# Routing of a mixture-of-experts layer: gates turned per sequence, running sums by segments of 128 tokens, index and gather by halves

**Profiler page.** The page is one execution under the profiler, slowest core; times in us unless marked ns, Lnnn a source line. Parts: engine busy times, 40 slices in busy tenths (PEclk is TensorE's granted clock), DMA queues, the critical chain, the costliest instruction groups (busy, mean ns, idle before and its releaser), DMA issues.

```text
span 1436.1 us, 19102 instructions
## 1 busy us (share of the span) xinstructions
PE 1243.0 (87%) x6360; PEld 776.0 (54%) x6360; DVE 856.7 (60%) x1837; ACT 759.3 (53%) x1560; POOL 289.3 (20%) x221
## 2 busy tenths in 40 slices
PE   4798998999899789899999999899998998119996
PEld 3465655566465454455645556455564556107885
DVE  5696397389449636477375754677565772683330
ACT  2794395478349416677276753676366762003231
POOL 4341141143115103200050001400022000001232
PEclk9899999999999899999999999999999999558998
DMA  2721600500240302600063000900018000502562
GB/s 98 140 99 35 99 1 1 114 19 2 55 78 2 119 1 63 114 1 1 0 122 85 1 1 1 184 23 1 1 36 171 1 1 15 176 8 82 151 186 44
DMA packets 73168, 83.71 MB, mean 58 GB/s; under 512 B 7202, under 2 KB 68466, under 8 KB 72692
## 3 DMA queue, kind: packets, MB, share of 16 engines
q1 hardware_dynamic: 69556, 76.19, 22.4%
q0 software_dynamic: 3520, 6.37, 2.1%
HBM read 44.71 MB, written 12.65 MB: 40 GB/s over the span
## 4 chain that ended last, share of the span: by engine, by line
PE 61%; DVE 18%; ACT 9%; issue 7%; POOL 2%; DMA 1%; SPq 0%; ACTq 0%; DVEq 0%; POOLq 0%
PE PS L896 8%; PE PS L362 8%; PE PS L349 6%; DVE ring L684 6%; ACT ring L424 4%; PE PS L844 4%; PE PS L1263 4%; PE PS L850 4%; PE PS L1245 4%; PE PS L558 3%; PE PS L919 3%; PE PS L740 3%; PE PS L570 3%; PE PS L336 2%; PE PS L335 2%
## 5 line engine op out<-in xcount | busy, mean ns | idle before, releaser
L642 ACT ACTIVATE ring<-ring,negmax 128x512 f32<-128x512 f32 x256 | 170.7, 715 | 67.7 <-DVE negmax L684 66.3
L424 ACT ACTIVATE ring<-PS,negmax 128x512 f32<-128x512 f32 x256 | 173.8, 688 | 44.3 <-DVE negmax L457 44.3
L457 DVE TENSOR_REDUCE negmax<-PS 128x1 f32<-128x512 f32 x256 | 164.8, 678 | 45.7 <-PE PS L336 44.8
L720 POOL TENSOR_SCALAR kl_stack<-vals,tscale 128x2048 f32<-128x2048 f32 x64 | 126.7, 1981 | 246.3 <-DVE negmax L684 246.2
L684 DVE CUSTOM_DVE_ANT_0 ring<-PS,kl_stack 128x512 f32<-128x512 f32 x256 | 161.6, 686 | 12.8 <-PE PS L545 11.2
L558 PEld LDWEIGHTS PS<-ident,ring 128*128 128x128 f32 x1024 | 118.4, 145 | 60.7 <-issue 32.5
L349 PE MATMUL PS<-ident,ring 128*128 128x128 f32 x1024 | 137.2, 277 | 15.6 <-ACT w0buf L407 6.9
L558 PE MATMUL PS<-ident,ring 128*128 128x128 f32 x1024 | 141.8, 284 | 9.7 <-ACT ring L642 4.3
L349 PEld LDWEIGHTS PS<-ident,ring 128*128 128x128 f32 x1024 | 113.7, 141 | 63.8 <-issue 25.5
L896 PE MATMUL PS<-wq1buf,hT 128*128 128x512 f32 x256 | 120.7, 600 | 1.0 <-ACT hT L265 1.0
L1002 POOL TENSOR_TENSOR ring<-obuf,ring 128x512 f16<-128x512 f32 x64 | 73.7, 1156 | 147.2 <-ACT ring L960 147.2
(11 more groups left out here) (173 smaller groups left out, 2316.5 us busy)
## 6 DMA issues: line engine op xcount, KB each, us to landing
q_stack<-ring SPq DMA_DIRECT2D x32, 256.0 KB, 5.6
k_stack<-ring SPq DMA_DIRECT2D x32, 256.0 KB, 5.0
kl_stack<-ring SPq DMA_DIRECT2D x32, 256.0 KB, 6.5
q_stack<-qk_parts SPq DMA_DIRECT2D x96, 64.0 KB, 3.2
k_stack<-qk_parts SPq DMA_DIRECT2D x96, 64.0 KB, 3.3
qk_parts<-wq1buf SPq DMA_DIRECT2D x16, 256.0 KB, 2.8
q_stack<-in_L_cond_fc1s SPq DMA_DIRECT2D x4, 1024.0 KB, 5.3
q_stack<-in_L_cond_fc2s SPq DMA_DIRECT2D x4, 1024.0 KB, 8.1
```

Source lines behind the costliest of these rows:

```text
L424: nc.scalar.activation(probs[t % 2][:, q * L:(q + 1) * L], PS[:, q, :], ACT.Exp, bias=negmax[:, t % 2, q:q + 1], scale=1.0, accum_out=rsum ...
L457: nc.vector.tensor_reduce(negmax[:, t % 2, q:q + 1], PS[:, q, :], AX.X, ALU.max, negate=True).then_inc(a.mx, 1)
L642: nc.scalar.activation(p, p, ACT.Exp, bias=negmax[:, n % 2, q:q + 1], scale=-1.0).then_inc(a.ex, 1)
L720: nc.gpsimd.tensor_scalar(bias_ring[:, n % 2 * RB:(n % 2 + 1) * RB], dist, tscale[:, t:t + 1], -1.0, ALU.mult, ALU.mult).then_inc(a.bias, 1)
```

**Timings so far.**

| what | value |
|---|---|
| median of 3 runs | 1438.86 us (1438.53 to 1442.83) |
| profiled execution, own time | 1437.91 us |
| its span | 1436.1 us |
| TensorE (PE) busy | 1243.0 us, 87% of the span |
| VectorE (DVE) busy | 856.7 us, 60% |
| ScalarE (ACT) busy | 759.3 us, 53% |
| chain that ended last, by engine | PE 61%, DVE 18%, ACT 9%, issue 7% |
| ScalarE copy of 128x512 fp32 from PSUM (L942) | 596 ns each |

**Reference program.**

```python
x = x + o @ Wout.T                                  # attention of the second layer
tok = x.reshape(-1, d)                              # 2048 x 256
gate = softmax(tok @ Wgate.T, axis=-1)              # 2048 x 8
k_cap = bs // E                                     # 256
vals, idx = jax.lax.top_k(gate.T, k_cap)            # for each expert its 256 tokens
idx_flat = idx.T.reshape(-1)
w = vals.T
g = _ln(tok[idx_flat], mlp_g, mlp_b).reshape(k_cap, E, d)
y = gelu(jnp.einsum('ked,ehd->keh', g, fc1s) + b1s, approximate=True)
y = jnp.einsum('keh,edh->ked', y, fc2s) + b2s
tok = tok.at[idx_flat].add((y * w[..., None]).reshape(-1, d))
```

**Modification.** Each sequence's gates are repeated over the lanes by `spread_dve` right after they are computed; the turn on TensorE and the copy on ScalarE are put into the second and third step of the next sequence's attention, and only the last sequence's stand in the route. `gate_rep` gets memory of its own. For the last sequence the norm's statistics are taken ahead of the gates and its application after the last repeat; `pick` is loaded before the last gates instead of behind the store of the rows. A second, small turn gives `seg`: partition 16e + n holds expert e's gates of the 128 tokens of tile n. Marks and running sums are taken over these 128 columns; two small matmuls (`lower`, `same`) give each segment the sum of those before it and each expert its total. `taken_n`, which the experts read, is built by repeating the 128 columns 16 times and masking all but the partition's own segment, and `pick` now sums an expert's 16 partitions instead of selecting one. The index is cast, and the gather issued, after each half of the count.

```diff
+        def norm_stats_dve(n, b, src):   # first part of norm_dve, up to veps
+        def norm_apply_dve(n, b, src):   # second part: wait for rstd, then xn
+        def spread_dve(b):
+            nc.vector.wait_ge(g["gate"], b + 1)
+            nc.vector.tensor_copy(spread.rearrange("p (n e l) -> p (n e) l", n=QT, e=E),
+                                  gates[:, b * QT:(b + 1) * QT, :].rearrange("p n e -> p (n e)").unsqueeze(2)
+                                  .broadcast_to([P, QT * E, LANES])).then_inc(ro["spread"], 1)
+        def spread_pe(b, bank):
+            nc.tensor.wait_ge(ro["spread"], b + 1)
+            for q in range(QT):
+                mm = nc.tensor.transpose(PS[:, bank, q * P:(q + 1) * P], spread[:, q * P:(q + 1) * P], ident[:, :])
+            mm.then_inc(ro["gates"], 1)
+        def spread_act(b, bank):
+            nc.scalar.wait_ge(ro["gates"], b + 1)
+            nc.scalar.activation(gate_rep[:, b * L:(b + 1) * L], PS[:, bank, :], ACT.Copy).then_inc(ro["rep"], 1)
...
+                if t == 1 and b > 0:                       # attn1_pe
+                    nc.tensor.wait_ge(a.vs, (b + 1) * 2 * QT)
+                    spread_pe(b - 1, 7)
...
+                if t == 2 and b > 0:                       # attn1_act
+                    spread_act(b - 1, 7)
...
         def route_pe():
-            for n in range(NT):
-                mm = nc.tensor.transpose(PS[:, n // QT, (n % QT) * P:(n % QT + 1) * P],
-                                         above_n[:, n * P:(n + 1) * P], ident[:, :])
+            spread_pe(B - 1, 0)
+            nc.tensor.wait_ge(ro["spread"], B + 1)
+            nc.tensor.transpose(PS[:, 1, 0:P], by_expert, ident[:, :]).then_inc(ro["gates"], 1)
...
+            nc.tensor.wait_ge(ro["marked"], 2)
+            nc.tensor.matmul(PS[:, 6, 0:2], lower, totals[:, :], start=True, stop=True)
+            nc.tensor.matmul(PS[:, 6, 4:6], same[:, :], totals[:, :], start=True, stop=True).then_inc(ro["n"], 1)
...
         def route_dve():
-            v.tensor_copy(above_n.rearrange("p (n e l) -> p (n e) l", n=NT, e=E),
-                          gates[:, :, :].rearrange("p n e -> p (n e)").unsqueeze(2).broadcast_to([P, NT * E, LANES]))\
+            v.tensor_copy(by_expert.rearrange("p (e n) -> p e n", e=E), gates[:, :, :].rearrange("p n e -> p e n"))\
                 .then_inc(ro["spread"], 1)
+            norm_apply_dve(3, B - 1, lambda b, q: xs[:, q, :])
...
-            v.tensor_scalar(above, gate_rep, least, None, ALU.is_gt).then_inc(ro["above"], 1)
-            v.tensor_scalar(level, gate_rep, least, None, ALU.is_equal).then_inc(ro["level"], 1)
-            v.tensor_tensor_scan(above_n, above, above, 0.0, ALU.add, ALU.max).then_inc(ro["above_n"], 1)
-            v.tensor_tensor_scan(level_n, level, level, 0.0, ALU.add, ALU.max).then_inc(ro["level_n"], 1)
+            v.tensor_scalar(above_s, seg, least, None, ALU.is_gt, ALU.add, accum_out=totals[:, 0:1])\
+                .then_inc(ro["marked"], 1)
+            v.tensor_scalar(level_s, seg, least, None, ALU.is_equal, ALU.add, accum_out=totals[:, 1:2])\
+                .then_inc(ro["marked"], 1)
+            v.tensor_tensor_scan(above_c, above_s, above_s, 0.0, ALU.add, ALU.max).then_inc(ro["above_n"], 1)
+            v.tensor_tensor_scan(level_c, level_s, level_s, 0.0, ALU.add, ALU.max).then_inc(ro["level_n"], 1)
+            v.tensor_copy(offs[:, :], PS[:, 6, 0:2]).then_inc(ro["offsets"], 1)
+            v.tensor_scalar(need[:, :], PS[:, 6, 4:5], -1.0, float(CAP), ALU.mult, ALU.add).then_inc(ro["offsets"], 1)
+            v.tensor_scalar(level_m, level_c, offs[:, 1:2], need[:, 0:1], ALU.add, ALU.min).then_inc(ro["level_n"], 1)
-            v.scalar_tensor_tensor(out=taken_n, in0=level_n, scalar=need[:, 0:1], in1=above_n,
-                                   op0=ALU.min, op1=ALU.add).then_inc(ro["taken"], 1)
+            v.scalar_tensor_tensor(out=taken_s, in0=above_c, scalar=offs[:, 0:1], in1=level_m,
+                                   op0=ALU.add, op1=ALU.add).then_inc(ro["above_n"], 1)
+            v.tensor_tensor(taken_n.rearrange("p (l k) -> p l k", l=LANES),
+                            taken_s.unsqueeze(1).broadcast_to([P, LANES, P]),
+                            lanemask[:, :].unsqueeze(2).broadcast_to([P, LANES, P]), ALU.mult).then_inc(ro["taken"], 1)
...
         def index_dve(e, ring_at):
             for h in range(HALVES):
                 v.tensor_scalar((above, level)[h], PS[:, 0:QT, :].rearrange("p a b -> p (a b)"), slot[:, h:h + 1], None,
                                 ALU.is_le, ALU.add, accum_out=idx_f[:, ring_at, h:h + 1]).then_inc(mo["idx_f"], 1)
+                v.wait_ge(mo["idx_f"], e * HALVES + h + 1)
+                v.tensor_copy(idx[:, ring_at, h:h + 1], idx_f[:, ring_at, h:h + 1]).then_inc(mo["idx"], 1)
-        def index_out_dve(e, ring_at):
-            v.tensor_copy(idx[:, ring_at, :], idx_f[:, ring_at, :]).then_inc(mo["idx"], 1)
...
         def gather_pool(e, ring_at):
-            hold(nc.gpsimd, "pool", mo["idx"], e + 1)
             for h in range(HALVES):
+                hold(nc.gpsimd, "pool", mo["idx"], e * HALVES + h + 1)
                 nc.gpsimd.indirect_dma_start(
...
+                else:                                      # SyncE's queue, last sequence
+                    sp.wait_ge(at[1].pv, B * PAIRS * QT)
+                    sp.dma_start(pick_f, t["pick"]).then_inc(ro["consts"], 16)
+                    sp.wait_ge(at[1].xa, B * QT)
+                    sp.dma_start(lower, t["lower"]).then_inc(ro["consts"], 16)
                 gate_sp(b)
-            sp.dma_start(pick_f, t["pick"]).then_inc(ro["consts"], 16)
...
                 dve.wait_ge(at[1].xa, (b + 1) * QT)        # VectorE, after the projection of b + 1
-                gate_max_dve(b)
-                norm_dve(3, b, lambda b, q: xs[:, q, :])
+                if ahead:
+                    gate_max_dve(b)
+                    norm_dve(3, b, lambda b, q: xs[:, q, :])
+                else:
+                    norm_stats_dve(3, b, lambda b, q: xs[:, q, :])
+                    gate_max_dve(b)
                 gate_dve(b)
+                spread_dve(b)
```

More of the change, by code:

```diff
@@ L158, in cond_seq_kernel @@
         ST = 32 // 4
-        gate_rep = ring[:, 0:B * L]
+        gate_rep = sb("gate_rep", [P, B * L])[:, :]
+        spread = obuf[:, 6 * CH:7 * CH]
+        by_expert = ring[:, 0:P]
+        seg, above_s, level_s, above_c, level_c, level_m, taken_s = [ring[:, k * P:(k + 1) * P] for k in range(1, 8)]
         above = ring[:, B * L:3 * B * L // 2].bitcast(bf16)
         level = ring[:, 3 * B * L // 2:2 * B * L].bitcast(bf16)
-        above_n = ring[:, 2 * B * L:3 * B * L]
-        level_n = ring[:, 3 * B * L:4 * B * L]
         taken_n = obuf[:, 0:B * L // 2].bitcast(bf16)
@@ L181, in cond_seq_kernel @@
         same = sb("same", [P, P])
+        lower = wout1[:, 0, 0:P]
+        lanemask = sb("lanemask", [P, LANES])
+        totals = sb("totals", [P, 2])
+        offs = sb("offs", [P, 2])
         slot = sb("slot", [P, HALVES])
@@ L230, in cond_seq_kernel @@
         ln = [Norm("ln_a"), Norm("ln_b"), Norm("ln_c"), Norm("ln_d")]
-        def norm_dve(n, b, src, width_off=0):
+        def norm_stats_dve(n, b, src):
             s = ln[n]
@@ L241, in norm_dve @@
             nc.vector.tensor_scalar(veps[:, :], mv[:, :, 1], EPS, None, ALU.add).then_inc(s.veps, 1)
+        def norm_apply_dve(n, b, src):
+            s = ln[n]
             nc.vector.wait_ge(s.rstd, b + 1)
@@ L245, in norm_dve @@
                                         ALU.subtract, ALU.mult).then_inc(s.xn, 1)
+        def norm_dve(n, b, src):
+            norm_stats_dve(n, b, src)
+            norm_apply_dve(n, b, src)
         def norm_pool(n, b):
@@ L370, in turn_sums @@
                     nc.tensor.wait_ge(a.vs, (b + 1) * 2 * QT)
+                    if b > 0:
+                        nc.tensor.wait_ge(ro["rep"], b)
                 nc.tensor.wait_ge(a.rep, m + 1)
@@ L1100, in cond_seq_kernel @@
         ro = {n: sem("route_" + n) for n in ("b2", "consts", "pick", "spread", "gates", "rep", "cand", "count", "ok", "n", "more",
-                                            "prefix", "above", "level", "need", "above_n", "level_n", "taken")}
-        R_CONSTS = 5 * 16
+                                            "prefix", "marked", "offsets", "above_n", "level_n", "taken")}
+        R_CONSTS = 7 * 16
         def route_pe():
-            nc.tensor.wait_ge(ro["spread"], 1)
-            for n in range(NT):
-                mm = nc.tensor.transpose(PS[:, n // QT, (n % QT) * P:(n % QT + 1) * P],
-                                         above_n[:, n * P:(n + 1) * P], ident[:, :])
-            mm.then_inc(ro["gates"], 1)
+            spread_pe(B - 1, 0)
+            nc.tensor.wait_ge(ro["spread"], B + 1)
+            nc.tensor.transpose(PS[:, 1, 0:P], by_expert, ident[:, :]).then_inc(ro["gates"], 1)
             nc.tensor.wait_ge(ro["consts"], R_CONSTS)
@@ L1115, in route_pe @@
```

(66 more changed lines are left out.)

**Predicted.** The serial chain between the last sequence's attention and the first expert, where TensorE idles, was taken to set the end. Savings of 10.3, 8.9 and 1.1 us (20.3) less 3.5 in the attentions gave net 16.8: 1422 us, range 1417 to 1428.

**After the run.** Faster: a run takes 1.3% less time than it did.

The kernel after takes 1417.97 us (median of 4 runs, 1417.37 to 1422.83) against 1438.69 us of before (4 runs): a ratio of 0.9865, 95% interval 0.9843 to 0.9886, that is 16 to 23 us less. The profiled execution of after was the slowest of its four (1422.83 us, span 1421.0 us).

What follows compares the result with a forecast made beforehand.

Steps and rivals of the forecast that it cites:

- Ahead of the search: From the last logits' maximum to the search: new chain starts the search at 1223.8 instead of 1234.1, 10.3 us saved.
- Behind the search: Marks, scans and sum after the search, mostly over 128 instead of 2048 columns: about 4.9 us left, 8.9 saved.
- The gather: First gather's issue overlaps the second count: about one 1 us issue and its gap freed, less a cast, 1.1 us saved.
- The attentions: Three attentions each take four more transposes, a ScalarE copy, a short VectorE copy: about 1.2 us each, 3.5 us lost.
- The way it could have been slower: Three attentions stall at their second head until VectorE finishes the gates: about 36 us back, 1455 us; chance of slower 0.02.
- A clock that comes back sooner: Rival in the long-sums run: TensorE idles less, clocks higher at first expert; gathered-rows-to-end stretch would grow over 0.5 us; no chance given.

**Why the prediction was right, and where its sum was off.**

The main cause of the measured -20.7 us is the serial chain between the last attention and the first expert, where TensorE has little to do. It became 10.6 us shorter ahead of the search, 8.6 us behind it and 1.3 us at the first gather, and each of three attentions gave back about half a microsecond. The traces add up to 19.6 us outside the first layer; the rest, 1.1 us, is less than the 1.9 us by which medians of the kernel before lie apart here (1438.7 and 1436.8 us). The measured 1417.97 us lies 1.0 us above the lower end of the range of 1417 to 1428; the mechanism held, and most of the distance to the 1422 us forecast is one term, the price of the attentions.

**Ahead of the search: 10.3 us forecast, 10.6 measured.** The forecast put the search right behind VectorE's own chain of gates, norm and cast, with the load of `pick` and the turned gates both ready earlier. That is what the trace after shows: 4.04 us from the maximum of the logits to the search instead of 14.67, with no idle time on VectorE between the last gates and the cast. The margin was small, however: the copy of the last turned gates is over at 1228.80, beside the cast and not under the norm as forecast. In the run with the load alone moved ahead, where the search waited for the copy, it began 0.34 us behind the copy's end; by that, as an estimate, the copy would have allowed it here at 1229.14, against 1229.24 as it was. The two chains now end almost together, so that shortening one of them alone would win next to nothing. No part of the change explains this by itself. With the load put back alone, the stretch was 7.0 us longer (1424.7 us in all); with all turns put back alone, 4.5 us longer (1420.2 us); with the norm put back in one piece, 3.9 us longer (1423.0 us). These sum to 15.4 us, more than the 10.6 that all three gained together. And the load moved ahead alone, in the kernel before, won only 2.2 us, because the copy of the turned gates then set the start. The turns alone and the norm alone were not tried in the kernel before. Chains that run side by side and end at one point have no prices that can be added: the later one counts.

**Behind the search: 8.9 us forecast, 8.6 measured.** Sums over 128 instead of 2048 columns brought the stretch from 13.76 to 5.17 us; with the long sums alone put back it was 13.76 again, and the kernel took 1425.2 us. The forecast's named terms (1.3 us for marks and scans, 0.9 for four small operations, 2.35 for one long pass) add up to 4.55 us, not to the 4.9 it used; the 0.35 between them is not named and is presumably what it left unhidden of the two small matmuls, for which VectorE waited 0.45 us. Marks and scans took 1.28 us. The one pass over 2048 columns that remains, a product of two fp32 operands, was forecast at about 2.35 us and took 2.29. The Trainium skill, page "VectorE: DVE Perf Modes", section "The perf-mode tier table (the rule you actually need)", gives the fp32 `tensor_tensor` its lowest rate, 2293 ns for 2048 elements; the trace agrees.

**The gather: 1.1 us forecast, 1.3 measured.** Each half of the index is now cast, and its gather issued, right after that half's count, so the first issue of 1.06 us lies under the second count. This is read from the traces; no run put it back alone.

**The attentions: 3.5 us forecast, 1.3 to 1.6 measured.** The forecast named, for each of the three attentions that now turn the gates of the sequence before, four transposes on TensorE (0.9 us), a ScalarE copy (0.6 us) and a short VectorE copy, and charged about 1.2 us, without saying what of the 1.5 us and more was hidden. This is the term that was mis-sized, and it makes up most of the difference between the 16.8 us forecast and the 19.6 us that the traces give without the first layer: 2.2 us here (3.5 less 1.3) and 0.6 in the search, at the gather and behind it. Two things went wrong. First, the forecast took a quarter of the 3.63 us that 16 transposes cost in the route (the stretch from the last gates to the first gather), 0.9 us. But in the route TensorE's granted clock is low. A window of the route in the kernel before:

```profile
1220.00:1292.00 72.00, 12.07 (x40) 8.14 (x40) 50.69 (x82) 1.95 (x2) 3.62 (x4) 0.52 0.27 91
```

And in the kernel after, a window of the attentions and one of the route:

```profile
1000.00:1200.00 200.00, 188.95 (x976) 110.01 (x974) 125.17 (x240) 122.85 (x291) 27.16 (x29) 0.99 0.18 38
...
1226.00:1278.00 52.00, 10.78 (x33) 6.72 (x33) 38.38 (x78) 0.77 (x2) 2.02 (x2) 0.51 0.32 113
```

A line gives a stretch, its length, then busy time of TensorE, weight load, VectorE, ScalarE and GpSimd, the granted clock, the share and the GB/s of the DMA. In the attentions the granted clock is 0.99, the 2.4 GHz level; in the route of before, where TensorE is busy for 12.07 of 72 us, it is 0.52, and in that of after, with 10.78 of 52 us, 0.51: close to the 1.2 GHz level. So the four transposes in the last attention of after are followed by the next turn 0.43 us later, half of what was forecast:

```profile
1112.03 0.60 PE L343 MATMUL PS<-ident,obuf 128*128 128x128 f32 x4
1112.46 1.05 PE L377 MATMUL PS<-ident,ring 128*128 128x128 f32 x8
```

The Trainium skill, page "TensorE: Matmul & The Clock Gate", section "What's actually happening", names the two rates, 1.2 and 2.4 GHz, the lower one for a TensorE that is idle or cold; the trace agrees, with 0.51 where TensorE mostly stands idle. Second, TensorE's transposes were charged although TensorE stood waiting at that place in any case: from the attention's first score to the turn that follows it is 4.55 us in before and 4.57 in after, so the four transposes cost 0.02 us. VectorE's short copy is over at 1100.6 there, and VectorE's next instruction starts at 1108.6, so the copy costs nothing either. What counted was ScalarE's copy one step later: it stands ahead of the copy of turned probabilities on which TensorE waits. TensorE's wait there is 0.79 us in before and 1.27 in after, and with that copy made twice each attention lost another 0.49 us.

**The way it could have been slower** was a stall at the second head until VectorE had finished the gates (1455 us forecast). It did not occur: in the last attention the repeat of the gates ends at 1100.6 and the turn starts at 1112.0.

**A clock that comes back sooner** because TensorE idles for less time could have been a further cause. From the first turn of gathered rows to the end the time fell by 0.55 us, and with the long sums put back, so that TensorE again idles 8.6 us longer, it rose by 0.2 us only. It is no large part. What makes the rest of these 0.55 us stays open; in the traces of the other runs the same stretch differs by up to 0.7 us without a change in the sums.

**What to carry to other kernels.**

Where a serial chain stands between two full stages, list every chain that ends at the same point (here a load, a turn with its copy, a norm with a cast) and shorten them together, since one alone is worth only the distance to the next: 2.2 us for the load by itself, 7.0 us once the others were out of the way. Prices for work that moves to another stage must be read from rows of that stage, at its clock, and only the engine on which the others wait is charged. And when a long scan on each lane only repeats what the neighbouring lanes do, cut it into segments: 16 lanes, a sixteenth of the columns and two small matmuls took 5.2 us instead of 13.8.

**What was not expected of the hardware.**

Unchanged code drifts by more than some of the effects studied here. The first layer's stretch from about 245 us to the second layer's first norm took 296.3 us in the profiled run of after and 289.1 us with all turns put back, with the same instructions there; by the windows of the kernel after and of the kernel with the turns put back, the granted clock was 0.94 and 0.97:

```profile
245.00:541.00 296.00, 265.04 (x1380) 166.66 (x1378) 181.89 (x462) 161.23 (x267) 69.37 (x38) 0.94 0.19 47
```

```profile
245.00:534.00 289.00, 257.81 (x1380) 161.58 (x1378) 181.40 (x462) 161.14 (x267) 69.32 (x38) 0.97 0.20 48
```

What makes the clock fall there in one run and not in another was not tested.
